# GpSimd makes one copied band block of image 0; four dummy matmuls fewer; the strided convolution in two parts for every image

**Trace summary.** The page is one execution under the profiler, slowest core; times in us unless marked ns, Lnnn a source line. Parts: engine busy times, 40 slices in busy tenths (PEclk is TensorE's granted clock), DMA queues, the critical chain, the costliest instruction groups (busy, mean ns, idle before and its releaser), DMA issues.

```text
span 449.5 us, 8529 instructions
## 1 busy us (share of the span) xinstructions
PE 424.1 (94%) x3414; PEld 184.7 (41%) x3414; DVE 290.1 (65%) x710; ACT 208.5 (46%) x423; POOL 25.1 (6%) x37
## 2 busy tenths in 40 slices
PE   5898389889999999999999999999999999999996
PEld 2243126353346225623553345423462356345431
DVE  5885788838775885678576868487668426811322
ACT  1054407637564654485447546555546544621100
POOL 1000000100010001000010001000100000000000
PEclk9999779899999999999999999999999999999999
DMA  8900950388329952798159824993218521744244
GB/s 218 255 6 15 233 124 4 93 178 197 83 84 209 226 127 82 155 207 200 43 136 215 210 49 118 224 221 83 84 48 190 137 72 28 173 98 129 55 111 116
DMA packets 53847, 58.85 MB, mean 131 GB/s; under 512 B 6304, under 2 KB 43376, under 8 KB 52784
## 3 DMA queue, kind: packets, MB, share of 16 engines
q1 hardware_dynamic: 53472, 57.91, 54.6%
q10 hardware_dynamic: 336, 0.40, 0.3%
HBM read 17.95 MB, written 16.78 MB: 77 GB/s over the span
## 4 chain that ended last, share of the span: by engine, by line
PE 88%; DVE 7%; ACT 2%; issue 1%; POOL 0%; ACTq 0%; DVEq 0%; POOLq 0%
PE conv_ps L465 38%; PE wide L540 13%; PE mats L562 7%; PE wide L595 7%; PE wide L517 4%; PE mats L579 3%; PE conv_ps L654 3%; PE wide L552 2%; PE mats L568 2%; PE conv_ps L480 2%; PE mats L487 1%; DVE raw L881 1%; DVE x L773 1%; PE mats L489 1%; PE cols L475 1%
## 5 line engine op out<-in xcount | busy, mean ns | idle before, releaser
L465 PE MATMUL conv_ps<-band,conv_w 128*64 128x512 f32 x768 | 181.1, 602 | 0.6 <-ACT conv_w L1065 0.6
L465 PEld LDWEIGHTS conv_ps<-band,conv_w 128*64 128x64 f32 x768 | 48.4, 135 | 89.1 <-issue 84.2
L773 DVE SCALAR_TENSOR_TENSOR x<-conv_ps,x 128x512 f32<-128x512 f32 x64 | 43.7, 683 | 57.5 <-PE conv_ps L465 57.3
L1124 ACT ACTIVATE raw<-raw,neg_max 128x512 f32<-128x512 f32 x64 | 45.5, 711 | 69.5 <-DVE neg_max L949 64.2
L1055 ACT ACTIVATE band<-x,neg_mr,rstd 64x2048 f32<-64x2048 f32 x28 | 58.6, 2096 | 1.6 <-PE conv_ps L465 1.1
L540 PE MATMUL wide<-band,weight_sb 128*64 128x210 f32 (+3 forms) x240 | 58.4, 645 | 0.0
L1140 ACT ACTIVATE x<-wide,mean_x 128x512 f32<-128x512 f32 x64 | 38.9, 688 | 26.7 <-PE wide L595 26.6
L913 DVE BATCH_NORM_STATS2 bn<-x 128x6 f32<-128x512 f32 x64 | 39.6, 680 | 5.3 <-ACT x L1140 4.8
L881 DVE TENSOR_SCALAR_CACHE_REDUCE raw<-wide 128x512 f32<-128x512 f32 x64 | 40.3, 686 | 4.1 <-PE wide L517 3.7
L800 DVE BATCH_NORM_STATS2 bn<-xin 128x6 f32<-128x512 f32 x64 | 39.2, 677 | 2.8 <-DMA xin<-x 2.7
L929 DVE STREAM_TRANSPOSE raw<-raw 128x1024 f32<-128x1024 f32 x32 | 39.5, 1236 | 0.1
(11 more groups left out here) (99 smaller groups left out, 339.9 us busy)
## 6 DMA issues: line engine op xcount, KB each, us to landing
out<-x SPq DMA_DIRECT2D x124, 128.0 KB, 2.4
xin<-x SPq DMA_DIRECT2D x28, 512.0 KB, 8.4
band<-band SPq DMA_DIRECT2D x31, 260.0 KB, 4.1
band<-band SPq DMA_DIRECT2D x30, 243.8 KB, 4.2
kT<-kT SPq DMA_DIRECT2D x16, 196.0 KB
kT<-kT_ends SPq DMA_DIRECT2D x16, 196.0 KB
xin<-x SPq DMA_DIRECT2D x8, 192.0 KB, 4.5
weight_sb<-weights SPq DMA_DIRECT2D x1, 816.5 KB, 7.9
```

The source lines that it names most:

```text
L465: mm = nc.tensor.matmul(conv_ps[64 * h:64 * h + 64, c % CONV_BANKS, :], conv_w[slot][:, h, kw, :], band[slot][h][:, PPC * c:PPC * (c + 1), ...
L773: V.scalar_tensor_tensor(y, conv_ps[:, c % CONV_BANKS, :].rearrange("p (g w) -> p g w", w=W), 0.0, y, ALU.max, ALU.add).then_inc(y_out, 1)
L1124: A.activation(logits[:, n, i], logits[:, n, i], ACT.Exp, bias=neg_max[:, i:i + 1], accum_out=part[:, i, n:n + 1]).then_inc(exp_done, 1)
```

**Timings so far.**

| | before |
|---|---|
| time, median of 3 runs | 451.17 us (450.66 to 451.49) |
| profiled execution | 451.36 us, span 449.5 us |
| PE busy | 424.1 us (94%) |
| DVE, ACT, POOL busy | 290.1, 208.5, 25.1 us |
| shares of the chain that ended last | PE 88%, DVE 7%, ACT 2%, POOL 0% |
| dummies in steps 0 and 1 (60 matmul records, two for each dummy) | 30.1 us |
| strided convolution (240 matmul records) | 58.4 us |

**Task.**

```python
def _L1_conv_ref(x, w_qk, weight, temperature):
    qk = lax.conv_general_dilated(x, w_qk, (3, 3), 'VALID', ...)     # the strided convolution
    q, k = jnp.split(qk, 2, axis=1)                                  # both normalised per image
    ...                                                              # 5 x 5 correlation attn of q and k
    ak = lax.conv_general_dilated(attn..., weight, (1, 1), 'VALID', ...)
    kern = weight[None] + ak / norm(ak) * temperature
    out = lax.conv_general_dilated(x, kern, (1, 1), 'SAME, one group per image')
    return jax.nn.relu(out)

x = x + _L0_conv_ref(_gn(x), w_phi, w_theta, w_g, w_mask)
x = x + _L1_conv_ref(_gn(x), w_qk, weight, temperature)
```

**Patch.** GpSimd computes the block `band[slot][1][0:32]` of image 0 in two parts from `x1`, with the mean and the inverse root, where two DMA copies filled it before. TensorE waits for that by a semaphore of its own. In step 1 the dummies between the logits and the maximum go from 2, 3 and 1 to 0, 2 and 0. The strided convolution, cut in two parts before for the first and the last image, is cut for all. A line of only "..." marks what is left out.

```diff
@@ halos
                 for part, h in order:
                     sp.wait_ge(band_own[h], per(t, 2, part + 1))
-                    for dst, src in copies[part, h]:
+                    for dst, src in copies[part, h][int(t == 0 and h == 1):]:
                         sp.dma_start(dst, src).then_inc(band_halo[part], 16)
@@ await_band
+                if b == 0:
+                    pe.wait_ge(band_pooled, part + 1)
                 for h in range(HALVES):
                     pe.wait_ge(band_own[h], per(b, 2, part + 1))
                 if part == 0:
-                    pe.wait_ge(band_halo[0], per(b, 64, 64))
+                    pe.wait_ge(band_halo[0], per(b, 64, 64) - 16)
                 elif b < B - 1:
-                    pe.wait_ge(band_halo[1], per(b, 80, 80))
+                    pe.wait_ge(band_halo[1], per(b, 80, 80) - 16)
                 else:
-                    pe.wait_ge(band_halo[1], per(b, 80, 48))
+                    pe.wait_ge(band_halo[1], per(b, 80, 48) - 16)
...
@@ strided_conv
                 await_band(b, 0)
-                if b in (0, B - 1):
+                if True:
                     cuts = (0, BAND_CUT // 3, None)
                 else:
                     await_band(b, 1)
                     cuts = (0, None)
@@ step of TensorE
                 fill(3)
-                idle(2)
+                idle(0 if kern else 2)
                 if first:
                     make_logits(t, slot, 1, used=kern)
                 fill(4)
-                idle(3)
+                idle(2 if kern else 3)
                 if first:
                     pe.wait_ge(max_own, per(t, 1, 1))
                     nc.tensor.transpose(ps_maxT, mx2[:], ident).then_inc(max_turned, 1)
                 fill(1)
-                idle(1)
+                idle(0 if kern else 1)
@@ step of GpSimd
                 if first:
                     inverse_root(rstd[1][:], vareps[1][:], y_vareps, t, y_rstd)
                 if ahead and not kern:
+                    pool.wait_ge(y_neg, 1)
+                    for g0, g1 in ((0, BAND_CUT), (BAND_CUT, PAIRS - 1)):
+                        G.tensor_scalar(band[slot][1][0:32, g0 + 1:g1 + 1, 1:1 + W], x1[t % 3][96:128, g0:g1],
+                                        mean[1][96:128], rstd[1][96:128], ALU.subtract, ALU.mult
+                                        ).then_inc(band_pooled, 1)
+                        pool.wait_ge(band_pooled, 1 + int(g0 > 0))
                     inverse_root(rstd[0][:], vareps[0][:], x_vareps, t + 1, x_rstd)
```

More of the change, by code:

```diff
@@ L236, in build @@
         band_copied = [sem(f"band_copied{h}") for h in range(HALVES)]
+        band_pooled = sem("band_pooled")
         qk_bank = sem("qk_bank")
```

**Forecast.** TensorE was taken to bound the kernel; dummies -0.6, cut convolution +0.5 and GpSimd delay +0.4 summed to +0.3 us, no measurable change: 451.4 us predicted, between 450.1 and 453.0.

**After the run.** Run time went up by 2.6%.

The changed kernel takes 462.82 us (median of 4 runs, 462.32 to 463.46) against 451.25 us before: a ratio of 1.0258, 95% interval 1.0245 to 1.0271, or 11.6 us slower. The forecast was 451.4 us and no change.

What follows compares the result with a forecast made beforehand.

Steps and rivals of the forecast that it cites:

- Where it acts: Ahead of image 0's strided convolution, a GpSimd, VectorE and TensorE chain sets the pace: image 1's statistics, logits and maximum.
- The GpSimd term: Two GpSimd instructions, 2 to 3.3 us each, queued ahead of image 1's inverse root: 0.4 us of delay.
- VectorE's band pass: Running at the same time, it might slow the two GpSimd instructions, ending them later than 52.3 to 55 us.
- The dummies: Four dummies removed around image 1's logits and maximum: about 0.9 us at best, 0.6 us counted as saved.
- the last dummy: From 66.53 to 67.55 us, it outlives the reduce giving the maximum across partitions by about 0.5 us.
- The first two dummies: They hold TensorE, so VectorE reaches the second half of image 1's logits 0.45 us late.
- a later rise of the clock: Without the first two dummies, run at a low clock, it may rise later; 0.6 us saved counted, 0.9 at best.
- The cut convolution: Strided convolution split for images 1 to 6 adds matmuls: 6 x 0.08 = 0.5 us cost, buying nothing.
- The two DMA copies: The copies taken away from image 0's band were not waited for.

**Why the prediction was wrong.**

The main cause of the measured slowdown: two GpSimd instructions took 16.08 us where 4 to 6.6 had been estimated, and as long as one of them runs, tensor_scalar instructions of VectorE from SBUF to SBUF wait. Two such waits stand on image 1's path: a band pass grew from 1.35 to 8.21 us, a tensor_scalar of four elements from 0.23 to 4.36, 11.0 us together, of the 11.6 us measured. With the two DMA copies put back in place of the GpSimd instructions, the kernel took 451.79 us, a ratio to before of 1.0008 (0.9998 to 1.0018).

- **Where it acts: right.** The prediction saw that, ahead of image 0's strided convolution, image 1's statistics, logits and maximum set the pace, through VectorE and GpSimd. The delay entered there and nowhere else: the strided convolution started 11.5 us later, and the rest of the kernel took 382.0 us against 381.7.

- **The GpSimd term: the step that failed, in its size and in its mechanism.** The prediction priced each instruction at 2 to 3.3 us, from a fill of 2240 elements in 1.96 us. A fill is no measure of arithmetic: the two took 8.32 and 7.67 us (7.09 for the first where it had constants and nothing held it), and a plain copy of 1920 elements in place of the second 2.65. Then it looked for the harm in GpSimd's queue, where image 1's inverse root stands behind the two, and counted 0.4 us. The root never waited for them: GpSimd had been idle for 1.61 us when VectorE released it. With the root put ahead in the queue, it ran on time, and the kernel still took 463.76 us, as VectorE's four passes over image 1 then took 16.25 us in place of 2.98. The prediction did name VectorE's band pass, but only as something that might slow GpSimd; the other direction, VectorE held by GpSimd, had no term. With the first GpSimd instruction alone the time was 458.2 us, and GpSimd stood idle for 5.25 us before the root. The size alone would have broken the forecast as well, by its own path: at 3.46 ns an element the two take 13.7 us unhindered, so from 48.6 us they would end at about 62.4, and the root, which started at 54.99 before, would stand behind them for some 7 us. This is an estimate; in the changed kernel VectorE's lateness covered that wait.

- **Who holds whom.** In the changed kernel VectorE's first band pass took its usual 1.35 us, and the second, begun at 49.82, ended only at 58.03, about 1 us after GpSimd's first instruction. With constants in GpSimd's first instruction, GpSimd had the first turn, and VectorE's first pass took 8.23 us. Whoever had the second turn waited for the whole instruction of the other: VectorE by some 7 us, GpSimd by about 1.3 (8.32 us in place of 7.09). The recorded starts don't tell which it is: VectorE's stands 0.06 to 0.07 us ahead in both kernels. The batch-norm statistics (1.88 us) and their aggregate (0.37 us) ran beside GpSimd at their usual length.
- **The dummies: predicted to save 0.6 us, saved nothing.** With the DMA copies in place and four dummies fewer, it took 10.57 us from image 1's first logits to the strided convolution, against 10.44 before. One part of the sum came out: the last dummy, seen as outliving the reduce across partitions by 0.5 us, was in the way, and from the end of the second half of the logits to the strided convolution it is 3.82 us in place of 4.29. The other part turned round. The first two dummies, seen as holding TensorE up by 0.45 us, had run while VectorE emptied the PSUM banks that both halves of the logits use, and while the granted clock rose from 0.50, the level of 1.2 GHz, to 1.00, the level of 2.4 GHz. Without them the second half waited 1.74 us for the banks and then took 2.01 us at 0.50, where it had taken 1.14 us at 1.00, and counted from the first logits it ended 0.6 us later than before. The prediction named a later rise of the clock, and took only 0.3 us off for it.

- **The cut convolution: a cost of 0.5 us foreseen, none shown.** Alone on the kernel before it measured 451.54 us, a ratio of 1.0003 (0.9993 to 1.0012), which leaves room for 0.5 us and for nothing. In the trace image 1's convolution took 7.14 us cut and 7.11 whole, 0.03 us where 0.08 had been counted for each image. That the cut buys nothing held: a gain of more than 0.3 us lies outside the interval.

- **The two DMA copies: right.** In the trace before and in the one with the copies put back, no idle time of TensorE stands before image 0's strided convolution, so taking them away could give no time.

The range, 450.1 to 453.0 us, reached 1.6 us above the forecast, which counted a delay of 0.4 us through GpSimd; image 1's root started 11.3 us later.

**What to carry to other kernels.**

Before moving work to an idle GpSimd, look at what VectorE does meanwhile: here a long GpSimd instruction stopped tensor_scalar passes of VectorE from SBUF to SBUF until it ended, and even one of four elements took 4.36 us. Price GpSimd arithmetic by a row of the same operation, not by a fill. In a trace such waiting shows as length and not as idle time, so compare the mean of the same line between two kernels before looking for a semaphore.

**What the runs showed of the hardware.**

- GpSimd's tensor_scalar with two operations took about 3.46 ns for each element of a partition (7.09 us for 2048, with the first turn), constants or scalars from SBUF nearly alike (7.24 us with the latter), with or without a move across partitions (8.32 and 8.31 us, both behind a VectorE pass). With one operation it was about 2.6 ns, an estimate: 5.0 us for 1920 elements from the end of the VectorE pass that held it; a copy of 1920 took 2.65 us, part of it behind a VectorE pass.
- A gap of 0.1 us between two GpSimd instructions was enough to let VectorE in. In the changed kernel the second band pass ended at 58.03 us, while GpSimd's second instruction is recorded from 57.05 on.
- ScalarE was not held: its two band passes took 4.08 us together in the changed kernel, as before, with GpSimd at work beside them.
- VectorE's batch-norm statistics, from SBUF to SBUF too, were not held (1.88 us for three). What sets them apart from the tensor_scalar passes, and whether a pass that reads PSUM would be held, was not tried.
